# A graph attention kernel: the softmax reciprocals pass through a blockwise transpose on VectorE on their way to DRAM

**Profile.** How to read it: one execution, slowest core, us unless ns; L and a number is a source line. 1 busy time by engine, 2 the same in 40 slices (tenths; PEclk the granted TensorE clock), 3 DMA queues, 4 the chain that set the end, 5 groups by cost and what they waited for, 6 DMA issues and landing times.

```text
span 1848.4 us, 34333 instructions
## 1 busy us (share of the span) xinstructions
PE 1769.9 (96%) x11706; PEld 1512.5 (82%) x11706; DVE 1228.7 (66%) x2102; ACT 772.3 (42%) x1270; POOL 559.6 (30%) x874
## 2 busy tenths in 40 slices
PE   6999999999999999998999999999999999999998
PEld 6998454788998788888997888798888888988877
DVE  6998456547777766366776673677666836766576
ACT  4553221125666241245663322465544124655432
POOL 1000901303333732022336340233254402322373
PEclk9999999999999999999999999999999999999999
DMA  4003110314432412244323122345231313343221
GB/s 123 1 1 129 69 35 35 124 50 64 44 44 29 107 33 89 70 54 52 42 32 90 53 79 79 46 45 57 30 78 40 107 46 76 34 46 49 55 94 67
DMA packets 84072, 110.80 MB, mean 60 GB/s; under 512 B 35928, under 2 KB 46168, under 8 KB 83904
## 3 DMA queue, kind: packets, MB, share of 16 engines
q1 hardware_dynamic: 83904, 108.64, 27.6%
HBM read 86.62 MB, written 21.99 MB: 59 GB/s over the span
## 4 chain that ended last, share of the span: by engine, by line
PE 77%; DMA 9%; issue 4%; DVE 4%; POOL 3%; ACT 2%; DVEq 1%; SPq 1%; POOLq 0%; ACTq 0%
PE ps L1408 45%; PE ps L1441 11%; DMA mask<-mask_dram 6%; PE ps L1525 5%; PE ps L1474 4%; PE ps L1398 4%; PE ps L1341 3%; PE ps L1367 2%; PE ps L1467 2%; PE ps L1480 1%; DVE masked_s L1119 1%; DMA rep<-rec_dram 1%; ACT s L830 1%; POOL kh L675 1%; DMA x<-x_spill 1%
## 5 line engine op out<-in xcount | busy, mean ns | idle before, releaser
L1408 PE MATMUL ps<-kh,q_parts 128*128 128x512 f32 (+3 forms) x1440 | 324.9, 371 | 36.0 <-DVE small L1119 31.8
L1103 DVE TENSOR_TENSOR pT<-ps,pT 128x640 fp32r<-128x640 f32 (+1 forms) x320 | 243.9, 804 | 151.2 <-ACT pT L890 151.1
L1408 PE MATMUL ps<-yT,w 128*128 128x512 f32 (+1 forms) x1728 | 330.0, 352 | 0.0
L1408 PEld LDWEIGHTS ps<-kh,q_parts 128*128 128x128 f32 (+1 forms) x1440 | 250.0, 190 | 87.0 <-DVE small L1119 25.6
L890 ACT CAST pT<-ps 128x640 fp32r<-128x640 f32 (+1 forms) x320 | 202.4, 684 | 277.4 <-PE ps L1525 264.6
L1408 PEld LDWEIGHTS ps<-yT,w 128*128 128x128 f32 x1728 | 280.6, 189 | 44.9
L1408 PE MATMUL ps<-w,kh 128*128 128x512 f32 (+1 forms) x960 | 243.9, 406 | 12.2 <-POOL kh L675 10.1
L1408 PEld LDWEIGHTS ps<-w,kh 128*128 128x128 f32 (+1 forms) x960 | 180.4, 192 | 53.7 <-POOL kh L675 9.2
L830 ACT ACTIVATE s<-masked_s,small 128x1280 f32 (+1 forms) x156 | 215.0, 1378 | 16.5 <-DVE small L1122 16.5
L1441 PE MATMUL ps<-pT,v 128*128 128x256 f32 (+1 forms) x1600 | 216.6, 282 | 0.0
L1441 PEld LDWEIGHTS ps<-pT,v 128*128 128x128 f32 x1600 | 202.2, 192 | 0.0
(11 more groups left out here) (169 smaller groups left out, 2424.8 us busy)
## 6 DMA issues: line engine op xcount, KB each, us to landing
mask<-mask_dram SPq DMA_DIRECT2D x24, 640.0 KB, 10.6
x_spill<-x SPq DMA_DIRECT2D x36, 256.0 KB
x<-x_spill SPq DMA_DIRECT2D x36, 256.0 KB, 6.9
rep<-rec_dram SPq DMA_DIRECT2D x64, 128.0 KB, 7.9
w_raw<-in_L_gnn_m_w_dram SPq DMA_DIRECT2D x8, 1024.0 KB, 8.5
mask_y<-mask_dram SPq DMA_DIRECT2D x12, 640.0 KB, 10.7
mask_dram<-mask_out SPq DMA_DIRECT2D x10, 640.0 KB, 2.9
w_l<-in_L_gnn_W_dram SPq DMA_DIRECT2D x2, 2048.0 KB, 10.1
```

The costliest lines, as they stand in the source:

```text
L1103: nc.vector.tensor_tensor(pT[:, 1, places, k * P:k * P + R], turn_bank(half, R), pT[:, 0, places, k * P:k * P + R].bitcast(F32), ALU.subtr ...
L1408: mine = mm(to, left(a), right(b), start=first and n == 0, stop=final and n == 2)
```

**Old kernel.**

- median of three: 1856.9 us
- profiled execution, its own time: 1850.16 us
- its span in the profile: 1848.4 us
- TensorE busy: 1769.9 us (96%)
- VectorE busy: 1228.7 us (66%)
- ScalarE busy: 772.3 us (42%)
- GpSimd busy: 559.6 us (30%)
- granted clock, mean, as a share of full speed: 0.983
- DMA packets; of them under 512 B: 84072; 35928

**Computes.**

```python
q = (x @ wq + bq).reshape(N, H, Dh) * Dh ** (-0.5)
k = (x @ wk + bk).reshape(N, H, Dh)
v = (x @ wv + bv).reshape(N, H, Dh)
scores = jnp.einsum('ehd,ehd->eh', q[src], k[dst])
smax = jax.ops.segment_max(scores, src, num_segments=N)
ex = jnp.exp(scores - smax[src])
denom = jax.ops.segment_sum(ex, src, num_segments=N)
attn = ex / denom[src]
out = jax.ops.segment_sum(attn[:, :, None] * v[dst], src, num_segments=N)
return out.reshape(N, D) @ wo + bo
```

**Modification.** GpSimd writes the two columns of reciprocals of a pair into a padded array `rec` (128 x 32 numbers for each of two pairs, cleared once a block). VectorE transposes that array in blocks of 32 x 32 after the low part of the pair's second unit, so that in each group of 32 partitions row k holds the 32 reciprocals of unit k. SyncE waits for this transpose (before: for GpSimd's reciprocal) and stores four rows of 128 bytes for each of the two units (before: 128 single numbers of 4 bytes for each). The number of transfers and the load of `rep` stay.

```diff
-        rec = sb("rec", [P, 4, 2])
+        rec_rows = sb("rec_rows", [P, 4, 32])
...
+        rec = at("w", 26688, "rec", [P, 2, 32])
...
             def save_reciprocals(gh, i):
 
-                sp.wait_ge(rec_ready, i * U + 2 * gh + 2)
+                sp.wait_ge(rec_turned, i * GH + gh + 1)
                 for k in range(2):
-                    R = rows(2 * (gh // H) + k)
-                    sp.dma_start(rec_dram[gh % 4, k * P:k * P + R].rearrange("(p o) -> p o", o=1),
-                                 rec[0:R, gh % 4, k:k + 1]).then_inc(rec_saved[gh % 2], 16)
+                    sp.dma_start(rec_dram[gh % 4, k * P:(k + 1) * P].rearrange("(b r) -> b r", r=32),
+                                 rec_rows[k:P:32, gh % 4, :]).then_inc(rec_saved[gh % 2], 16)
...
-                nc.gpsimd.tensor_tensor(rec[0:R, gh % 4, k:k + 1], small[0:R, k, 3:4], minus_one[0:R, :],
+                nc.gpsimd.tensor_tensor(rec[0:R, gh % 2, k:k + 1], small[0:R, k, 3:4], minus_one[0:R, :],
                                         ALU.pow).then_inc(rec_ready, 1)
...
                 split_film(2 * i + 1)
+                pool.sem_inc(passed)
+                nc.gpsimd.memset(rec[:], 0.0).then_inc(rec_clear, 1)
+                pool.wait_ge(rec_clear, i + 1)
...
+            def turn_reciprocals(gh, i):
+
+                dve.wait_ge(rec_ready, i * U + 2 * gh + 2)
+                dve.sem_inc(passed)
+                nc.vector.transpose(rec_rows[:, gh % 4, :], rec[:, gh % 2, :]).then_inc(rec_turned, 1)
...
                     if k == 1 and u >= 2:
                         head_output(u // 2 - 1, i)
                     weights_low(u, i)
+                    if k == 1:
+                        turn_reciprocals(u // 2, i)
```

More of the change, by code:

```diff
@@ L368, in gnn_kernel @@
         scored, masked, negm_s, exp_done = sem("scored"), sem("masked"), sem("neg_max"), sem("exp_done")
-        den_s, rec_ready, scaled = sem("denominator"), sem("reciprocal"), sem("head_scaled")
+        den_s, rec_ready, rec_turned, scaled = sem("denominator"), sem("reciprocal"), sem("reciprocal_turned"), sem("head_scaled")
+        rec_clear = sem("reciprocals_cleared")
         rec_saved = [sem(f"reciprocal_saved_{n}") for n in range(2)]
```

**After the run.** The kernel now needs 2.5% less time.

The changed kernel takes 1805.39 us (median of eight, 1803.64 to 1806.99); beside it the kernel before took 1852.05 us (median of eight, 1848.06 to 1857.85). The ratio is 0.9745, 95% interval 0.9729 to 0.976: 2.5% faster, some 47 us. The profiled execution took 1805.92 us, with a span of 1804.2 us.

The account below looks back on a forecast made before the run. Attention was taken as bound by TensorE, stopped mainly by late mask tiles (VectorE waits 22.9 us). Twelve tight tiles landing 0.9 us later add 11 us to 1856.9, giving 1868 us, between 1838 and 1892 in 8 cases of 10.

Parts of the forecast that it names:

- twelve tight mask loads: Attention stage: loads of tiles 5, 7, 9 in four blocks, queued behind the stores; late ones make VectorE, then TensorE, wait.
- stores and mask load would leave some 3 us later: SyncE's issue in attention: waiting for VectorE's low part and transpose moves stores and mask load about 3.2 us later.
- the case of nothing gained in the queue: Slow case for the tight mask loads: lighter stores save nothing, so 12 x 3.2 us bring 1895.
- the lighter stores would bring 2.3 us of landing time: Queue ahead of mask loads: 8 short rows replacing 256 single numbers gain about 2.3 us, between none and 7.
- +0.9: Net effect per tight mask tile: lands 0.9 us later, charged as 12 x 0.9 = 11 us.
- the upper bound of 7 us: Mask load landing: 10.6 us at the median, 3.7 at best, so at most 7 us lost to company.
- the other side: Rival: single numbers slow mask loads; landing shrinks 5 us or more, about 1836 us; faster by over 0.5% had 0.28.
- 2 us for the ends of the blocks: Each block's end waits for a broadcast load behind the same stores: perhaps another 2 us in all.
- The sum itself: Whole kernel: 1856.9 + 11 = 1868 us.
- the transposes cost nothing: VectorE's 80 transposes, a few tenths of a us each, fall where it has room; nothing charged.

**Why the prediction was wrong.**

The main cause of the measured outcome: the reciprocals stored as single numbers, side by side, held up the large loads issued behind them. Mask loads took 10.6 us to land at the median and take 5.0 now. With the same 4-byte stores sent 512 bytes apart the kernel took 1806.02 us; with them side by side, in a place that nobody reads, 1865.53 us; the changed kernel takes 1805.39 us. The late loads then reached TensorE as late mask tiles (33 us, by the length of the attention stages) and, as far as the waits show, as late loads at the ends of the blocks (13.5 us).

- That the change acts through twelve tight mask loads (tiles 5, 7 and 9 of each of the four blocks, whose place comes free only shortly before they are needed): right, for the larger part. With only the order of issue changed, those loads ahead of the stores, the kernel before fell from 1872.32 to 1819.67 us.
- That stores and mask load would leave some 3 us later, because they wait for VectorE's low part: right (3.2 us), and it would have been dear. With the changed kernel's waits and single numbers side by side as before, the kernel took 1947.92 us against 1870.21, 78 us more, twice the 12 x 3.2 = 38 us that were put down for the case of nothing gained in the queue. VectorE then waited for all twelve tight tiles, 84.4 us in all against 25.2, and TensorE's clock fell further (mean granted 0.96).
- That the lighter stores would bring 2.3 us of landing time: this is the step that failed, a term of the right kind and too small. The twelve tight loads went from 12.6 to 4.9 us at the median, 7.7 us less. So 3.2 - 7.7 = -4.5 us a load, and no wait is left, where +0.9 was predicted. Even the upper bound of 7 us was too low: it was worked out from the median of 24 mask loads, 10.6 us, of which only eight are tight, while the tight ones took 10.5 to 15.6 us. And a third of that bound was then chosen without a row that said so. A row that spoke against it was there to be read: the DMA engines are marked busy for 0.39 of the first attention stage while they move 46 GB/s.
- That the other side would be 1836 us if the single numbers were the cause: the mechanism was named, its price too low by 30 us. It counted the 22.9 us that VectorE waits for mask tiles 5 and 9, and added 2 us for the ends of the blocks. But the attention stages gave 33.3 us, 22.4 of it idle time of TensorE and 10.9 of it busy time, because TensorE runs at half clock for a while after a long wait: after one of 4.94 us, nine matmuls took 3.57 us instead of 1.98. Over the whole span TensorE's busy time, for the same 11706 matmuls, fell from 1769.9 to 1752.7 us. The ends of the blocks gave 13.5 us more, with the other sign than the forecast's 2 us.
- The sum itself left out those 2 us: with them it is 1870 and not 1868 us. Beside the miss of 63 us that is small.
- That the transposes cost nothing: right. Each takes 0.20 us, and a kernel with no stores and no transposes at all took 1805.91 us, no less than the changed kernel.

The Trainium skill, "DMA: Bandwidth & Descriptors", in its specifications, gives 512 bytes as the least transfer for full rate and says that below it a read-modify-write is done. If that made every small store dear, the 4-byte stores would be so wherever they go. These runs show less: stores of 4 bytes, 512 bytes apart, cost nothing that shows in the kernel's time (1806.02 us against 1805.91 with no store), and only side by side did they slow anything. What happens in the memory is not in any trace here, so why packed numbers stall the loads stays open. Which distance is enough, or whether it is the distance between neighbours or the size of the stretch written that counts, was not tried either; known are 4 bytes (slow), 512 bytes (not slow), and the rows of 128 bytes, four to a unit, side by side (not slow).

**What to carry to other kernels.**

Look at what stands next to a scattered store and not at the store: its own packets may take 9 ns while the loads around it take twice their time and more. The sign in the profile is a large busy share of the DMA engines at few GB/s, with loads that take far longer than the shortest of their kind. Where numbers must go out one by one, give them room (512 bytes served here), turn them into rows first, or issue the loads that are tight ahead of them. Read the landing time of the loads that matter, not the median of all loads of their kind. And price a long stall of TensorE with the slow clock behind it, not with the wait alone.

**What the runs showed of the hardware.**

- Many 4-byte writes into the same 512 bytes of DRAM (128 of them for each unit) go with stalls of other packets: 162 of 1024 packets of 5120 bytes took over 1 us, up to 7.0 us where 0.196 us is the median; with the same writes 512 bytes apart it was 11, up to 1.5 us.
- More bytes did not matter: as many stores, of 512 bytes each instead of 4, gave 1804.79 us.
- The kernels without packed single numbers agree across chips within 2 us (1804.79 to 1806.02), while the kernel before took 1852.05 us on one chip and 1870.21 and 1872.32 on others.
